# Row numbers for indirect gathers: written by VectorE two blocks ahead instead of by GpSimd at each block

### What is the reference?

```python
x = x + _L0_gnn_ref(xn, edges, W0, b0, W1, b1, gamma, beta) + _L0_mix_ref(xn[None], ...)[0]
x = x + _L0_ffn_ref(layernorm(x)[None], ..., L0_ffn_edge_index)[0]

# in _L0_gnn_ref, 206,250 edges counted in both directions are pairs (src, dst):
agg = jax.ops.segment_sum(h_nbr[src], dst, num_segments=num_verts)     # rows of 256 floats
# in _L0_ffn_ref, 131,072 edges and a loop at each node:
e = leaky_relu(a_src[src] + a_dst[dst], 0.2)
e_max = segment_max(e, dst)
ee = exp(e - e_max[dst]); denom = segment_sum(ee, dst); alpha = ee / (denom[dst] + 1e-16)
agg = segment_sum(h[src] * alpha[:, :, None], dst)                     # 4 heads, 4 values each
```

### What was edited?

VectorE writes the row numbers of block q + 2 into the half of the tile that block q has used, as soon as it knows that the gathers of block q are done: in the neighbour sum behind its wait for TensorE's sums, in the graph attention behind its wait for the gathered rows. Blocks 0 and 1 are written ahead. A semaphore `numbered` tells GpSimd; its own copy and the drain behind it are gone. The loops are cut so that no number is written past the last block.

```diff
+    def number(self, q, b):
+        self.nc.vector.tensor_copy(self.numbers[:, UB * b:UB * b + UB], self.src_list[:, bass.ds(q * UB, UB)]).then_inc(self.numbered, 1)
+
     def gather(self, pool, q, b):
+        self.e.hold(pool, self.numbered, q + 1)
         self.e.hold(pool, self.summed, q + 1)
-        self.nc.gpsimd.tensor_copy(self.numbers[:, UB * b:UB * b + UB], self.src_list[:, bass.ds(q * UB, UB)])
-        pool.drain()
         for i in range(UB * b, UB * b + UB):
             self.nc.gpsimd.indirect_dma_start(
...
-    def accumulate(self, v, q, b, psG, Y):
+    def accumulate(self, v, q, b, psG, Y, more=True):
         tiles = self.e.chunk_tiles(v, self.tile_row, q)
         self.e.hold(v, self.summed, q + 3)
+        if more:
+            self.number(q + 2, b)
         for s, t in enumerate(tiles):
...
             G.stage(0, 0)
+            G.number(0, 0)
+            G.number(1, 1)
...
                     def step(q, b, j, more):
+                        hold(pool, numbered, q + 1)
                         hold(pool, diag_ready, q + 1)
                         hold(pool, rest_diag_ready, q + 1)
-                        nc.gpsimd.tensor_copy(numbers[:, b, :], e.gat_src[:, bass.ds(q * UB, UB)])
-                        pool.drain()
                         for s in range(UB):
                             nc.gpsimd.indirect_dma_start(out=rows[:, b, s, :], out_offset=None, in_=e.tab_d,
...
-                    def spread(q, b, j):
+                    def number(q, b):
+                        V.tensor_copy(numbers[:, b, :], e.gat_src[:, bass.ds(q * UB, UB)]).then_inc(numbered, 1)
+
+                    def spread(q, b, j, more):
                         for s in range(UB):
                             hold(v, gathered[b * UB + s], j * 16 + 16)
+                        if more:
+                            number(q + 2, b)
                         V.tensor_copy(rows_all[:, bass.ds(q * UB, UB), :], rows[:, b, :, 0:MSG])
...
+                    number(0, 0)
+                    number(1, 1)
                     v.sem_inc(diag_ready, 2)
```

More of the change, by code:

```diff
@@ L596, in __init__ @@
         self.tile_row = e.sb(kind + "_tile_row", [1, blocks * UB], i16, own)
-        self.staged, self.summed = e.sem(kind + "_staged"), e.sem(kind + "_summed")
+        self.staged, self.summed, self.numbered = e.sem(kind + "_staged"), e.sem(kind + "_summed"), e.sem(kind + "_numbered")
         self.gathered = [e.sem(f"{kind}_gathered{i}") for i in range(2 * UB)]
@@ L1156, in blocks @@
                 for b in range(2):
-                    step(j * 2 + (MIXED + b), b, j + MIXED // 2, True)
+                    step(j * 2 + (MIXED + b), b, j + MIXED // 2, 2)
             for b in range(2):
-                step(GNN_BLOCKS - 2 + b, b, GNN_BLOCKS // 2 - 1, b == 0)
+                step(GNN_BLOCKS - 2 + b, b, GNN_BLOCKS // 2 - 1, 1 - b)
         @block.gpsimd
@@ L1173, in step @@
                     G.stage(q + 1, 1 - b)
-                G.accumulate(v, q, b, psG, Y)
+                G.accumulate(v, q, b, psG, Y, more == 2)
             blocks(v, step)
@@ L1418, in expert_phase @@
             nil = e.sb("nil", [P, 1], f32, own2)
-            rest_diag_ready = e.sem("gat_rest_diag_ready")
+            rest_diag_ready, numbered = e.sem("gat_rest_diag_ready"), e.sem("gat_numbered")
             row_in, node_ready, oh_ready, diag_ready, masked = e.sem("gat_row_in"), e.sem("gat_node_ready"), e.sem("gat_oh_ready"), e.sem("gat_diag_ready"), e.sem("gat_masked")
@@ L1423, in blocks @@
             def blocks(eng, step):
[L1425 to L1428, removed]
+                with eng.Fori(0, BLOCKS // 2 - 2) as j:
+                    step(j * 2 + 1, 1, j, 2)
+                    step(j * 2 + 2, 0, j + 1, 2)
+                step(BLOCKS - 3, 1, BLOCKS // 2 - 2, 2)
+                step(BLOCKS - 2, 0, BLOCKS // 2 - 1, 1)
+                step(BLOCKS - 1, 1, BLOCKS // 2 - 1, 0)
             with nc.Block() as block:
@@ L1496, in step @@
                     def step(q, b, j, more):
-                        spread(q, b, j)
+                        spread(q, b, j, more > 1)
                         largest(q - 1, 1 - b)
+                    number(0, 0)
+                    number(1, 1)
                     v.sem_inc(diag_ready, 2)
@@ L1502, in _ @@
                     hold(v, row_in, 16)
-                    spread(0, 0, 0)
+                    spread(0, 0, 0, True)
                     blocks(v, step)
```

### Where does the old version spend its time?

The page is one execution under the profiler, slowest core; times in us unless marked ns, Lnnn a source line. Parts: engine busy times, 40 slices in busy tenths (PEclk is TensorE's granted clock), DMA queues, the critical chain, the costliest instruction groups (busy, mean ns, idle before and its releaser), DMA issues. The chain is left out here.

```text
span 15460.3 us, 230158 instructions
## 1 busy us (share of the span) xinstructions
PE 11253.5 (73%) x45932; PEld 7209.3 (47%) x45933; DVE 9064.3 (59%) x28884; ACT 6013.0 (39%) x15907; POOL 4834.8 (31%) x6006
## 2 busy tenths in 40 slices
PE   5666666655767877678767877678656666699989
PEld 3333233323434754357433664347422222289989
DVE  6999999987545455454544445454445555544432
ACT  2665556654200321013200232003246666666633
POOL 0000000001554545455455545555235555500000
PEclk8888888988856997589866999579768888855599
DMA  1000000001333233322433233332200000100000
GB/s 36 1 1 2 1 1 1 1 2 30 116 95 77 70 91 111 87 76 69 107 106 85 70 75 116 99 77 70 52 9 7 7 7 7 7 1 0 0 20 9
DMA packets 473744, 694.65 MB, mean 45 GB/s; under 512 B 120949, under 2 KB 355765, under 8 KB 473527
## 3 DMA queue, kind: packets, MB, share of 16 engines
q0 software_dynamic: 211200, 488.71, 13.2%
q1 hardware_dynamic: 262326, 204.02, 4.2%
HBM read 601.84 MB, written 90.50 MB: 45 GB/s over the span
## 5 line engine op out<-in xcount | busy, mean ns | idle before, releaser
L611 POOL DMA_INDIRECT gnn_rows<-hn_d,gnn_numbers x3616 | 3458.3, 956 | 3309.5 <-issue 3304.9
L620 PE MATMUL psG<-gnn_rows,gnn_onehot 128*128 128x256 f32 x7232 | 2987.7, 524 | 1523.1 <-DMA gnn_rows<-hn_d,gnn_numbers 1425.8
L627 DVE TENSOR_TENSOR Y<-Y,psG 128x256 f32 x3616 | 1524.0, 421 | 2564.1 <-PE psG L620 2014.4
L620 PEld LDWEIGHTS psG<-gnn_rows,gnn_onehot 128*128 128x128 f32 x7232 | 1416.3, 235 | 2957.2 <-DMA gnn_rows<-hn_d,gnn_numbers 2329.7
L1455 PE MATMUL psM<-gat_diag,gat_onehot 128*128 128x512 f32 x2352 | 1378.0, 741 | 815.8 <-ACT gat_diag L1469 815.7
L572 PE MATMUL psL<-gnn_R,gnn_L 128*128 128x452 f16 x6448 | 1306.3, 357 | 337.2 <-ACT gnn_L L559 304.3
L1443 POOL DMA_INDIRECT gat_rows<-tab_d,gat_numbers x1176 | 1123.7, 955 | 986.9 <-issue 986.9
L608 POOL COPY gnn_numbers<-gnn_src 128x4 int32 x904 | 192.3, 213 | 3904.4 <-issue 3592.6
L1455 PEld LDWEIGHTS psM<-gat_diag,gat_onehot 128*128 128x128 f32 x2352 | 532.8, 238 | 1660.3 <-DVE gat_diag L1483 950.8
L1469 ACT ACTIVATE gat_diag<-ident,nil,gat_rows 128x128 f32<-128x128 f32 x2352 | 937.8, 480 | 654.9 <-DMA gat_rows<-tab_d,gat_numbers 654.5
L535 DVE TENSOR_SCALAR gnn_R<-chunk_no,chunk_of 128x452 f16<-128x452 f16 x3224 | 1099.0, 416 | 0.0
(11 more groups left out here) (290 smaller groups left out, 18307.2 us busy)
## 6 DMA issues: line engine op xcount, KB each, us to landing
gnn_rows<-hn_d,gnn_numbers POOLq DMA_INDIRECT x3616, 2.8
k_d<-KV SPq DMA_DIRECT2D x196, 128.0 KB
v_d<-KV SPq DMA_DIRECT2D x196, 128.0 KB
q_d<-QT SPq DMA_DIRECT2D x196, 128.0 KB, 1.8
KIN<-k_d SPq DMA_DIRECT2D x196, 128.0 KB, 2.3
VIN<-v_d SPq DMA_DIRECT2D x196, 128.0 KB, 2.9
QIN<-q_d SPq DMA_DIRECT2D x196, 128.0 KB, 2.3
gat_rows<-tab_d,gat_numbers POOLq DMA_INDIRECT x1176, 2.4
```

The source lines that it names most:

```text
L611: self.nc.gpsimd.indirect_dma_start(out=self.rows[:, i, :], out_offset=None, in_=self.rows_d, in_offset=bass.IndirectOffsetOnAxis(ap=self. ...
L620: last = self.nc.tensor.matmul(psG[:, i, :], self.onehot[:, i, :], self.rows[:, i, :], start=True, stop=True)
L627: self.nc.vector.tensor_tensor(Y[:, t, :], Y[:, t, :], psG[:, UB * b + s, :], ALU.add)
```

### How fast was the old version?

| | before |
|---|---|
| median of 3 runs | 15425.31 us (15409.89 to 15428.27) |
| profiled execution, span | 15460.3 us |
| TensorE busy | 11253.5 us, 73% |
| VectorE busy | 9064.3 us, 59% |
| ScalarE busy | 6013.0 us, 39% |
| GpSimd busy | 4834.8 us, 31% |
| gathers of the neighbour sum | 3616, 956 ns each |
| gathers of the graph attention | 1176, 955 ns each |
| copies of row numbers, neighbour sum | 904, 213 ns each |

### What happened to the run time?

Run time went down by 10.4%.

The kernel after takes 13819.99 us (median of 4 runs, 13814.35 to 13825.66), the kernel before 15426.79 us in the same comparison. The ratio is 0.8959, with a 95% interval from 0.8947 to 0.8972: 1607 us less. The profiled execution fell from 15460.3 to 13812.6 us, by 1647.7 us.

What follows compares the result with a forecast made beforehand. GpSimd's gathers were taken as the bound, with TensorE or ScalarE taking over before the 2745 us ceiling. Savings of 160 (feed-forward), 950 (other stages) and 440 us (attention list) sum to 1550 us, so about 13,900 us, range 13,500 to 14,650.

Steps and rivals of the forecast that it cites:

- the idle 2.48 us: GpSimd, between copy and first gather of a block: the price of the drain, removed by the change along with the copy.
- That GpSimd bounded the kernel where the change acts: Gathers bound the kernel there; a block falls from 7.43 to 5.06 us of GpSimd, ceiling 2745 us over both lists.
- Near TensorE's 70% to 75%: Three layer stages other than feed-forward: 576 blocks fall to about 5.8 us, where TensorE takes over; 950 us.
- VectorE has time for one small copy: VectorE, busy 181.04 of 400 us, can take one small copy of numbers per block.
- The feed-forward stage: TensorE, already busy 355.70 of 400 us, lets 320 blocks fall only from 7.5 to about 7.0 us: 160 us.
- The attention list: ScalarE, busy 276.89 of 400 us, allows about 5.8 instead of 7.3 us a block: 440 us.
- That the gap belongs to the first gather behind a semaphore wait, and stays: Rival: gap stays and each block waits another 0.3 us for VectorE's numbers, about 15,780 us; slower had chance 0.03.
- nothing but the copies goes: Case where the gap only stays: the copies' 228 us are all that goes, giving 15,200 us.

### Why was the prediction right?

The prediction was 13,900 us, in a range of 13,500 to 14,650 us, with 0.94 for faster; the kernel took 13,820 us. Its main cause was named rightly. That it lay 80 us from the measured time was luck in part, since the terms of its sum were off in both directions and made up for each other: for the feed-forward stage, the three other stages of a layer and the attention list it had 160, 950 and 440 us, the profiled executions show 416, 852 and 384 us.

**The cause: the drain, which waits until GpSimd's own gathers have landed.** The prediction took the idle 2.48 us between the copy and the first gather of a block for the price of the drain, since nothing else set that gather apart; this passed over the copy, which stood there too, and did not say what the drain waits for. With the drain alone put back into the changed kernel, and no copy on GpSimd, the kernel took 15,405 us, as long as the kernel before beside it (15,407 us). With the copy alone put back it took 13,847 us. The trace of before shows what the drain waits for: in 887 blocks the next block's first gather starts 0.93 to 0.95 us (middle nine tenths) after the last gather of the block before has landed, while that landing comes 1.7 to 4.0 us after the gather's record ends, 1.82 us in the median. A second drain behind the first added only 0.07 us to this. So at each of 1198 blocks GpSimd stood still for a transfer of which nothing was needed for the next gathers. The Trainium skill's page "Perfetto Trace Analysis" (DMA Instruction — SWDGE (GPSIMD)) says that the record of such a DMA ends when its descriptors have been generated and not when the data has moved; the 1.82 us agree.

**That GpSimd bounded the kernel where the change acts: right, and it stopped being so nearly everywhere.** A block, four gathers, was worked out to need 5.06 us of GpSimd. In the second stage of a layer (keys and values read back) it took 5.00 us, with its gathers 0.30 us apart: GpSimd alone bounds that stage, and its 192 blocks gave 466 of the 1648 us of the two profiled executions.

**"Near TensorE's 70% to 75%", 5.8 us a block in the three other stages of a layer: a wrong mechanism with a sum nearly right.** TensorE's busy share came out near that, at 70% to 77%, but it stops none of the three. The second stage went below the 5.8 us, since TensorE's busy share was no fixed need: for the same matmuls (568 and 569 records) it was busy 245.03 us before, at a granted clock of 0.58, and 169.41 us after, at 0.85. The first stage (projections) and the third (attention output) stayed above, at 6.8 and 6.9 us, held by VectorE as the next paragraph shows. Forecast for the three were 950 us; they gave 202 + 466 + 184 = 852 us, and the changes from stage to stage took 40 us of this back.

**"VectorE has time for one small copy": the step that failed.** The prediction read it from a busy share, 181.04 of 400 us, in a stretch that holds parts of the second and the third stage. In the third stage alone VectorE was busy 195.69 of 371.5 us, and 99.7 us of its idle time were a wait for TensorE's sums; once GpSimd was quicker its waits for other engines shrank to 7.1 of 333.2 us in all, and VectorE was full with 62% busy. The remainder is mostly idle time that the profile puts down to issue, which means that it shows nothing the engine waited for: 48.2 us of it ahead of the numbers' copy, up to 1.2 us at a time. Without that copy idle stretches of up to 1.2 us stood ahead of the first addition instead, so they are not the copy's own; the code loads four tile numbers into registers there, and whether this is their cause was not tried. When VectorE left out all numbers but those of the first two blocks the kernel took 13,659 us, 161 us less, and the blocks of the first and third stage became 0.2 to 0.3 us shorter. They did not come down to 5 us, GpSimd's gap of about 2 us stayed, then for TensorE's sums, and VectorE waited for TensorE in 22.8 of the third stage's 317.2 us. So VectorE's whole order of work, and not the late numbers, holds these stages. The Trainium skill's page "Perfetto Trace Analysis" (Identifying the Most-Contended Engine) calls VectorE's busy share a fair measure of how close it is to roofline. This case's trace disagrees where that share is read as room for more work: at 62% busy VectorE held the third stage and waited for other engines in 7.1 of its 333.2 us.

**The feed-forward stage: the right engine, the wrong size.** TensorE was named, and is busy 488.27 of 501.00 us, 97%, in the third layer. The prediction let a block fall from 7.5 to 7.0 us (160 us); it fell to 2007 / 320 = 6.3 us (416 us). The busy share it went by, 355.70 of 400 us, held fixed, would have allowed 6.7 us, and it stopped short of that. But the busy time itself fell from 523.77 to 488.27 us, most of it in the matmuls on the gathered rows, whose busy time went from 187.3 to 154.4 us while the idle time ahead of them went from 60.2 to 1.2 us; why the same matmuls took less time was not tried. VectorE has a small part here too: with its copies left out the stage took 1966 us over the four layers, 41 us less.

**The attention list: a size near, the engine wrong.** Forecast were 440 us by ScalarE's 69% busy; measured were 384 us. ScalarE came to 83%, but VectorE, at 73% busy, waited for another engine or a transfer in under 15 of 1784 us, where it had waited 704.9 us for gathered rows before, while ScalarE waited 230.7 us for TensorE's results. With VectorE's copies left out the list took 54 us less.

**The rivals.** That the gap belongs to the first gather behind a semaphore wait, and stays, was priced at 15,780 us, and at 15,200 us if nothing but the copies goes. Both are refuted by the second stage, where the first gather of a block now stands behind two such waits and starts 0.30 us after the one before it has ended.

**What the move to VectorE was worth beside the drain's removal.** With the kernel before changed in one thing, a semaphore on GpSimd's copy waited for in place of the drain, the time was 13,985 us: 1421 us less than the kernel before beside it, where the change gave 1607 us. The Trainium skill's page "GPSIMD Engine Reference" (2.1 Instruction dispatch) asks for just such a wait on the producer's semaphore between two GpSimd instructions in a row, where the second reads what another of GpSimd's cores wrote; here it cost 0.81 us between copy and gather. With VectorE writing the numbers instead, the second stage took 144 us less, the feed-forward stage 112 us and the changes from stage to stage 41 us, and the first stage, the third stage and the attention list, where VectorE was full, took 48, 55 and 37 us more.

### What carries over to other kernels?

GpSimd's drain waited here for the gathers that GpSimd had issued, not only for the instruction ahead of it; where one small result is to be awaited, wait for that result's semaphore, or let another engine write it ahead. Look for idle time that a profile puts down to issue at the same distance behind each transfer's landing: here the landing times in the trace gave the stop away before any experiment. A small operation is free on another engine only as long as that engine waits for somebody; read what its waits end on, not its busy share, and read it for the time after the bottleneck is gone.

### What did the runs show of the hardware that was not expected?

GpSimd's drain waited for the landing of its indirect DMAs: the next gather started 0.93 us after the landing, whatever the row's length (1.82 us from record to landing for rows of 256 floats, 1.48 us for rows of 24). A second drain right behind the first, with the gathers landed, cost 0.07 us.

A wait of GpSimd for a semaphore raised by its own copy took 0.81 us, and went through while gathers issued ahead of it were still in flight: over 435 blocks the next gather started 0.76 us (median) before the last one ahead of it had landed.

In the second stage TensorE's granted clock went from 0.58 to 0.85 at nearly the same busy share (68% and 70%), with shorter pauses between its matmuls (0.20 and 0.13 us a matmul on average). Why it rose was not tried.
